# Attention values with the probabilities stationary, and six PSUM banks in the last stage

**Trace summary.** One profiled execution on the slowest core, in us unless ns is written; L12 is line 12 of the kernel. 1 busy time (PEld: TensorE's weight loads), 2 busy tenths in 40 slices (PEclk: granted clock), 3 DMA queues, 4 the chain that ended last, 5 costly groups with the idle time before them and its releaser, 6 DMA issues.

```text
span 3662.9 us, 55172 instructions; the slowest of 8 cores (3638.7 to 3662.9 us)
## 1 busy us (share of the span) xinstructions
PE 3139.9 (86%) x17501; PEld 1445.4 (39%) x17840; DVE 1634.3 (45%) x3034; ACT 2103.7 (57%) x2701; POOL 670.9 (18%) x729
## 2 busy tenths in 40 slices
PE   5899999999886888688988988998667999989895
PEld 3444444344332444334434434433233444444442
DVE  8433332333543666554444444434244444444442
ACT  4566666666684555455656566678433555555635
POOL 3312211211201333321121121121011001020202
PEclk9999999999998899899999999999888999999998
DMA  7100100000343333142243233225564002020202
GB/s 220 53 18 16 34 21 13 28 21 21 85 73 115 105 116 110 47 111 85 78 104 84 75 97 81 71 79 159 167 215 155 1 19 74 1 92 1 92 1 81
DMA packets 182674, 276.40 MB, mean 75 GB/s; under 512 B 25600, under 2 KB 124032, under 8 KB 182400
## 3 DMA queue, kind: packets, MB, share of 16 engines
q1 hardware_dynamic: 182400, 272.85, 24.8%
HBM read 191.00 MB, written 81.79 MB: 74 GB/s over the span
## 4 chain that ended last, share of the span: by engine, by line
PE 60%; DVE 12%; issue 11%; ACT 8%; DMA 5%; POOL 2%; SPq 1%; DVEq 0%; POOLq 0%; ACTq 0%; another core or an unknown queue 0%
PE ps L684 59%; DMA ao<-ao 2%; ACT junk L424 2%; ACT pf L1138 1%; POOL xn L1743 1%; DMA out<-xf 1%; DVE kT L1452 1%; ACT yS L1237 1%; ACT lr L1127 1%; DVE hi L1519 1%; ACT lr L1128 1%; DMA rst<-woutT 1%; ACT pd L1144 1%; PE ps L692 1%; ACT yS L1263 1%
## 5 line engine op out<-in xcount | busy, mean ns | idle before, releaser
L1138 ACT ACTIVATE pf<-ps,negM 128x1024 bf16<-128x1024 f32 x896 | 978.6, 1111 | 502.7 <-PE ps L684 473.7
L684 PE MATMUL ps<-qT,kT 128*128 128x512 bf16 (+3 forms) x2207 | 631.2, 365 | 31.0 <-ACT pf L1138 13.3
L684 PE MATMUL ps<-xnT,wqk 128*128 128x512 bf16 x1990 | 582.0, 380 | 80.6 <-DVE kT L1452 35.2
L684 PE MATMUL ps<-pf,v 128*128 128x512 bf16 x1734 | 523.5, 381 | 4.0 <-issue 1.0
L684 PE MATMUL ps<-hT,W 128*128 128x512 bf16 x1508 | 356.8, 383 | 26.3 <-ACT yS L1263 23.2
L684 PE MATMUL ps<-wout,ao 128*128 128x512 bf16 x993 | 252.4, 409 | 94.0 <-DMA ao<-ao 75.2
L684 PEld LDWEIGHTS ps<-qT,kT 128*128 128x128 bf16 x2304 | 190.3, 98 | 339.6 <-issue 208.6
L684 PEld LDWEIGHTS ps<-xnT,wqk 128*128 128x128 bf16 x2048 | 188.9, 98 | 325.0 <-issue 141.1
L684 PE MATMUL ps<-wv,xnT 128*128 128x256 bf16 x2048 | 281.9, 275 | 22.3 <-DVE kq L1428 6.5
L1773 POOL TENSOR_SCALAR_AFFINE_SELECT pd<-pd 128x256 bf16<-128x256 bf16 x256 | 113.8, 445 | 914.9 <-ACT pd L1144 911.8
L1263 ACT ACTIVATE yS<-ps,bcol 128x512 bf16<-128x512 f32 x192 | 129.7, 679 | 248.7 <-PE ps L684 247.5
(11 more groups left out here) (175 smaller groups left out, 3976.4 us busy)
## 6 DMA issues: line engine op xcount, KB each, us to landing
xr<-x SPq DMA_DIRECT2D x64, 512.0 KB, 3.2
qw<-qwT SPq DMA_DIRECT2D x48, 512.0 KB, 4.8
sc<-scT SPq DMA_DIRECT2D x384, 64.0 KB, 3.7
stage<-wqkvT SPq DMA_DIRECT2D x40, 512.0 KB, 4.2
xp<-x SPq DMA_DIRECT2D x32, 512.0 KB, 5.9
ao<-ot SPq DMA_DIRECT2D x128, 128.0 KB, 2.1
ao<-ao SPq DMA_DIRECT2D x32, 512.0 KB, 7.4
x<-x SPq DMA_DIRECT2D x32, 512.0 KB, 4.2
```

What stands on the lines that cost most here:

```text
L684: return e.matmul(out, lhs, rhs, start=start, stop=stop, skip_group_check=True)
L1138: e.activation(M.pf[f % RF][:], M.pair(b), AF.Exp, bias=bias, scale=SCALE)._wait_ge(S.sm, n + 1).then_inc(S.ex)
```

**Old kernel.**

| what | value |
|---|---|
| median of 3 runs | 3679.63 us |
| the 3 runs | 3661.87, 3679.63, 3951.59 us |
| the profiled execution's own time | 3664.45 us |
| its span on the slowest core | 3662.9 us |
| spans of the 8 cores | 3638.7 to 3662.9 us |
| TensorE matmul busy | 3139.9 us (86%) |
| ScalarE busy | 2103.7 us (57%) |
| DVE busy | 1634.3 us (45%) |
| GpSimd busy | 670.9 us (18%) |
| chain that ended last | PE 60%, DVE 12%, issue 11%, ACT 8%, DMA 5% |

**Reference program.**

```python
sim = jnp.einsum('bihd,bjhd->bhij', q, k)
sim = jnp.where(causal_mask, neg, sim)
attn = jax.nn.softmax(sim, axis=-1)
out = jnp.einsum('bhij,bjhd->bihd', attn, v)
out = out.reshape(b, n, DIM_INNER)
return jnp.einsum('bnf,cf->bnc', out, w_out)
...
x = x + _layernorm(_L0_attn_ref(_layernorm(x, axis=-1), ...), axis=-1)
x = x + _layernorm(_L0_ffn_ref(_layernorm(x, axis=-1), L0_ffn_rhs), axis=-1)
x = x + _layernorm(_L1_attn_ref(_layernorm(x, axis=-1), ...), axis=-1)
x = x + _layernorm(_L1_ffn_ref(_layernorm(x, axis=-1), ...), axis=-1)
```

**Change tried.**

- The value product has the probabilities stationary, a 128x128 tile a time, and the values moving with 129 columns, the last a one. The output has the queries on the partitions and the sum of the probabilities beside it. The matmuls with ones, the split of sums, their spreading, and Ln and Exp are gone.
- At the end of 512 queries DVE takes reciprocals and multiplies, in two halves; TensorE turns four 128x128 tiles back, and ScalarE copies them out. The halves go round three banks.
- The output is stored as [256-token block, 128, head, token]; loads of it have rows of 4 KB a partition.
- In the output projection of layer 0 the order of some pieces is another.
- The last stage goes round six banks, its groups wait for their input tile by tile, and z has other buffers. The loads of W4 and W5 come later.

```diff
-        self.v = [P(f"v{i}", [128, 32, 256], BF16, "V", 16384 * i) for i in range(2)]
+        self.v = [P(f"v{i}", [128, 64, 130], BF16, "V", 16640 * i) for i in range(2)]
...
         return self.ps[:, b, :].bitcast(BF16)
 
+    def out(self, f, t):
+
+        if f % 2 == 0:
+            return self.zf[t][:]
+        return self.zh[f][t][:] if t < 2 else self.zf[t - 2][:]
+
+    def o(self, hq, g):
+
+        return self.ps[:, 4 + (2 * hq + g) % 3, 0:260].rearrange("p (a b) -> p a b", a=2)
...
-            e.dma_start(out=heads[hq // 8, :, 512 * (hq % 8):512 * (hq % 8) + 512], in_=M.ot[hq % 2][:]).then_inc(od[hq % 2], 16)
+        if i - 5 in QEND:
+            hq = QEND[i - 5]
+            e.wait_ge(S.ex, NRING * l + RING_T[hq] + 1)
+            e.dma_start(out=heads[2 * (hq % 8):2 * (hq % 8) + 2, :, hq // 8, :].rearrange("r p t -> p r t"),
+                        in_=M.ot[hq % 2][:].rearrange("p (r t) -> p r t", r=2)).then_inc(od[hq % 2], 16)
 
 
 def load_heads(e, M, S, io, l, R):
 
     n = 16 * l + R
     need(e, S.zm, 2 * (n - 1))
-    e.dma_start(out=M.ao[R % 2][:], in_=io[f"ao{l}"].rearrange("h p t -> p h t")[:, :, 256 * R:256 * R + 256]).then_inc(
+    e.dma_start(out=M.ao[R % 2][:], in_=io[f"ao{l}"][R]).then_inc(
         (S.ap0, S.ap1)[R % 2], 16)
...
-    if kind == "L":
-        e.wait_ge(S.tt, 64 * l + arg + 1)
-        mm(e, M.bank(b), M.mean128[:], M.hi[arg % 2][:], True, True).then_inc(S.sm)
+    if kind == "T":
+        e.wait_ge(S.on, 2 * (64 * l + arg) + 2)
+        for s in range(4):
+            inst = e.transpose(M.turned(b)[:, tile_rows(s)], M.on[arg % 2][:, s, :], M.ident[:])
...
-    if first and hq >= 2:
-        if hq % 8 == 1:
-            e.wait_ge(S.oc, hq // 8)
-        else:
-            e.wait_ge(S.on, hq - 1)
-    v = M.v[(h // 2) % 2]
-    for c, (kc, p, off) in enumerate(parts(M, VALUE[i])):
-        inst = mm(e, M.bank(4 + hq % 2)[:, off:512], v[:, kc, 128 * (h % 2):128 * (h % 2) + 128], p,
-                  first and c == 0, last and c == 1)
-    if last:
-        inst.then_inc(S.sv)
-
-
-def pe_sums(e, M, S, l, i):
-
-    h, qt, form, k = VALUE[i]
-    j = i - 72 * h - q_first(qt)
-    steps = range(i - j % 4, i + 1)
-    if j < 4:
-        need(e, S.tt, 64 * l + 8 * h + qt)
-        if qt == 0:
-            for c in range(4):
-                mm(e, M.ps[32 * c:32 * c + 32, 6, :], M.zeros32[:], M.kT[h % 2][:, 0:512], True, False)
-    for n, s in enumerate(steps):
-        for c, (kc, p, off) in enumerate(parts(M, VALUE[s])):
-            x = 2 * n + c
-            inst = mm(e, M.ps[32 * (x % 4):32 * (x % 4) + 32, 6, off:512], M.ones32[:], p,
-                      j < 4 and x < 4 and qt > 0, i in QEND and x >= 2 * len(steps) - 4)
-    inst.then_inc(S.su)
+    tiles = parts(M, VALUE[i])
+    inst = None
+    for g in range(2):
+        todo = [(c, t, s) for c, t in enumerate(tiles) for s in (2 * g, 2 * g + 1) if 128 * s >= t[2]]
+        if first:
+            need(e, S.on, 2 * hq + g - 2)
+        for c, (kc, p, off), s in todo:
+            inst = mm(e, M.o(hq, g)[:, s % 2, 0:129], p[:, 128 * s - off:128 * s - off + 128],
+                      M.v[(h // 2) % 2][:, 2 * kc + h % 2, 0:129], first and c == 0 and s == 2 * g, kc == 4 * qt + s)
+        if form == "D" and g == k:
+            inst.then_inc(S.sv)
+    if form == "F":
+        inst.then_inc(S.su)
 
...
+def y_bank(y):
+
+    p = y % 80
+    return (4, 5, 6, 0, 1, 2)[p % 6] if p < 72 else 4 + p % 3
...
+    def ready(n, k, j):
+
+        if k in (2, 4):
+            e.wait_ge(S.de, 8 * second_ordinal(n - 2) + j + 1)
+        if k % 2 == 1:
+            e.wait_ge(S.yg, 8 * first_ordinal(n - 2) + j + 1)
...
-        if k in (2, 4):
-            e.wait_ge(S.de, 8 * (second_ordinal(n - 2) + 1))
-        if k % 2 == 1:
-            e.wait_ge(S.yg, 8 * (first_ordinal(n - 2) + 1))
         for oc in range(8):
             if k < 5:
                 y = y_groups(n) + oc
-                if y >= 3:
-                    first, count = Y_OWNER[y - 3]
+                if Y_BEFORE[y] is not None:
+                    first, count = Y_OWNER[Y_BEFORE[y]]
                     e.wait_ge(S.ae if first else S.de, count)
+                elif y >= 80:
+                    e.wait_ge(S.fz, 8 * (y // 80))
                 src = M.hT[g] if k % 2 == 0 else M.yS[s]
                 for j in range(NF):
-                    inst = mm(e, M.bank(4 + y % 3), M.W[k][:, j, tile_rows(oc)], src[:, j, :], j == 0, j == NF - 1)
+                    if oc == 0:
+                        ready(n, k, j)
+                    inst = mm(e, M.bank(y_bank(y)), M.W[k][:, j, tile_rows(oc)], src[:, j, :], j == 0, j == NF - 1)
                 inst.then_inc(S.yy)
...
-        if kind == "L":
+        if kind == "T":
             hq = 64 * l + arg
-            need(e, S.on, hq - 1)
-            e.activation(M.lr[hq % 2][:], M.bank(b), AF.Ln, scale=64.0)._wait_ge(S.sm, n + 1).then_inc(S.ex)
-            e.activation(M.lr[hq % 2][:], M.lr[hq % 2][:], AF.Exp, scale=-1.0)._wait_ge(S.ex, n + 1).then_inc(S.rn)
+            need(e, (S.od0, S.od1)[hq % 2], 16 * (hq // 2))
+            e.activation(M.ot[hq % 2][:], M.turned(b)[:, 0:512], AF.Copy)._wait_ge(S.sm, n + 1).then_inc(S.ex)
             continue
...
             if f >= RF:
-                e.wait_ge(S.su, 160 * l + F_BATCH[f - RF] + 1)
+                e.wait_ge(S.su, NFULL * l + f - RF + 1)
...
             e.activation(M.st("sd3", a - 6, 2), M.st("v3", a - 6, 2), AF.Sqrt).then_inc(S.m2)
         if R < 16:
             act_project(e, M, S, squares, 0, a)
+        first_head(R, 0)
+        if R < 16:
+            residual(a)
         if 3 <= R < 19:
             for t in (a - 6, a - 5):
                 e.wait_ge(S.x2, 32 + t + 1)
                 squares(e, M.x1[t % 8][:], M.st("ss4", t), S.o2, 32 + t + 1)
-        first_head(R, 0)
-        if R < 16:
-            residual(a)
-        if 3 <= R < 19:
             act_roots(e, M, S, 1, R - 3)
         if 2 <= R < 18:
             product(a - 4)
         if R < 16:
             act_project(e, M, S, squares, 0, a + 1)
             residual(a + 1)
+        first_head(R, 1)
         if 1 <= R < 17:
             for t in (a - 2, a - 1):
                 e.wait_ge(S.tp, t + 1)
@@ -1200,7 +1203,6 @@
         if R < 16:
             e.wait_ge(S.g1, R + 1)
...
-        if i - 3 in QEND:
-            hq = 64 * l + QEND[i - 3]
-            e.wait_ge(S.sv, hq + 1)
-            e.wait_ge(S.rn, hq + 1)
-            need(e, (S.od0, S.od1)[hq % 2], 16 * (hq // 2))
-            if hq % 8 == 7:
-                e.wait_ge(S.oc, hq // 8 + 1)
-            e.tensor_tensor(M.ot[hq % 2][:], M.oc[:] if hq % 8 == 7 else M.bank(4 + hq % 2), M.lr[hq % 2][:], ALU.mult).then_inc(S.on)
         if i < NSLOT:
             for g, kind, a, m in PLAN[l][0][2 * i] + PLAN[l][0][2 * i + 1]:
...
+        if i + 1 in QEND:
+            dve_normal(e, M, S, own, l, QEND[i + 1], 0)
         if i in QEND:
-            hq = 64 * l + QEND[i]
-            e.wait_ge(S.su, 160 * l + Q_BATCH[QEND[i]] + 1)
-            if hq >= 2:
-                e.wait_ge(S.sm, NRING * ((hq - 2) // 64) + RING_L[(hq - 2) % 64] + 1)
-            e.tensor_copy(M.hi[hq % 2][:], M.bank(6)).then_inc(S.hc)
-            e.scalar_tensor_tensor(M.hi[hq % 2][:], M.hi[hq % 2][:], M.lowrow[:], M.bank(6), ALU.mult,
-                                   ALU.add)._wait_ge(S.hc, hq + 1).then_inc(S.tt)
-            if hq % 8 == 7:
-                e.wait_ge(S.sv, hq + 1)
-                need(e, S.on, hq - 7)
-                e.tensor_copy(M.oc[:], M.bank(4 + hq % 2)).then_inc(S.oc)
+            dve_normal(e, M, S, own, l, QEND[i], 1)
         if l == 0 and i in (50, 55, 60):
             dve_bias(e, M, S, own, i // 5 - 10)
...
+def dve_normal(e, M, S, own, l, arg, g):
+
+    hq = 64 * l + arg
+    o = M.o(hq, g)
+    e.wait_ge(S.sv, 2 * hq + g + 1)
+    if hq >= 2:
+        e.wait_ge(S.sm, NRING * ((hq - 2) // 64) + RING_T[(hq - 2) % 64] + 1)
+    own(e.reciprocal(M.rr[:, 2 * g:2 * g + 2], o[:, :, 128]))
+    rr = M.rr[:, 2 * g:2 * g + 2].rearrange("p (a o) -> p a o", o=1).broadcast_to([128, 2, 128])
+    own.last(e.tensor_tensor(M.on[hq % 2][:, 2 * g:2 * g + 2, :], o[:, :, 0:128], rr, ALU.mult), S.on)
 
...
-        ("xr", [SEQ, D], F32, "Internal"), ("ao0", [H, 128, SEQ], BF16, "Internal"), ("ao1", [H, 128, SEQ], BF16, "Internal"),
+        ("xr", [SEQ, D], F32, "Internal"), ("ao0", [16, 128, H, 256], BF16, "Internal"), ("ao1", [16, 128, H, 256], BF16, "Internal"),
```

More of the change, by code:

```diff
@@ L46 @@
 QEND = {72 * h + q_first(qt + 1) - 1: 8 * h + qt for h in range(H) for qt in range(NQ)}
-BATCHES = [qt // 2 + 1 for qt in range(NQ)]
-def batch_of(h, qt, j):
-    return 20 * h + sum(BATCHES[:qt]) + j // 4
+NFULL = 56 * H
 def f_index(h, qt, k):
@@ L65, in ring_order @@
         if i - 2 in QEND:
-            out.append((i, "L", QEND[i - 2]))
+            out.append((i, "T", QEND[i - 2]))
     return out
@@ L273, in __init__ @@
```

(57 more changed lines are left out.)

58 lines of the change are left out of this document (16 added, 42 removed), and 2 rows, old and new, of the table SEMS.

**After the run.** Faster: a run takes 7.5% less time than it did.

The changed kernel took 3389.91 and 3393.60 us; the ratio to the kernel before is 0.9247, 95% interval 0.9186 to 0.9308, so it is faster by about 272 us.

The account below looks back on a forecast made before the run. TensorE was taken to bound attention in both layers. Attention 145, second output projection 40, last stage 35 and reordered stage of layer 0 10 make 230 us off 3662; forecast 3435 us, range 3360 to 3530.

Parts of the forecast that it names:

- the main cause: Attention of both layers: TensorE bounds it, busy about nine tenths in heads 0 to 6, so matmul time removed comes off.
- Net matmul time in attention: Attention of both layers: 235 us removed, 17.6 of it waits, against 69 us of matmul work added; 148 us net.
- The ones matmuls and the gaps around them: Attention: at least 288 batches of 0.55 us, 158 us; with shorter batches and drains, about 190 us removed.
- The value matmuls: Attention: 129-column matmuls at 56 to 60 ns add 30 + 10 = 40 us for 1152 slots.
- the slots on the diagonal: Attention, value product: a diagonal slot needs 580 ns against about 540, 10 us added.
- The rival, that weight loads don't hide behind 129 columns: Attention: 8448 matmuls take about 108 ns, not 58, adding 422 us, ending near 3850; chance of slower 0.04.
- Waits in attention: Attention: 17.6 us of waits for spreading the sums go; new waits for DVE's halves may cost 10.
- The term for the new halves: End of each 512 queries in attention: new waits for DVE's halves may cost 10 us.
- Head 7: Attention's last head, nearer ScalarE's bound, gives a little less: attention's gain is 145 us rather than 156.
- rows of 4 KB should save about 40: Second output projection: TensorE waits 61.9 us for loads of attention's output; longer rows save about 40.
- Stage between the layers: The reordered stage of layer 0 may give 10 us.
- Last stage: Last stage: waits at changes of item, 26.3 and 25.0 us, should fall by 35 us.

**Why the prediction was right in the whole and wrong in its parts.**

The prediction was 3435 us, 230 us off 3662, with a range of 3360 to 3530; the changed kernel took 3390 and 3394. The direction, the range and the main cause hold. The main cause is that TensorE bounds attention and has less to do there: its busy time in the two attentions fell by 144 us on one core, and with the attention alone changed the kernel took 0.951 of the time before (about 178 us off of the 272). The other stages were put at 40 + 35 + 10 = 85 us and gave 11.5 + 44.9 + 32.0 = 88; that these sums agree is luck, as each of the three terms was wrong and the errors cancel.

**Net matmul time in attention: held in the sum.** The prediction took out 235 us, 17.6 of it waits, and added 69 us of matmul work, so 148 us of TensorE's time net; 144 were measured. Inside it two terms were too large and in part offset each other. The ones matmuls and the gaps around them were put at 190 us. That is what they held: start to start, the 320 batches in the trace of the kernel before take 167 us, and 0.09 us ahead of each makes 29 more. It is not what came off: with their columns taken out the kernel took 90 us less, and TensorE's busy time fell by 115 us on core 1 (109 and 106 on cores 3 and 5). With the small matmul that was left given a 128-column stationary tile it fell by another 38 and 36 on cores 3 and 5, which makes 141 to 148, and the kernel took 23 to 26 us less. The value matmuls were put at 40 us more; at 56 ns each a full slot (256 keys by 512 queries) takes 0.45 us against 0.43, about 20 us in all. Of the 40, 10 stood for the slots on the diagonal, and there the sum itself was wrong: ten matmuls, 580 against 540 ns, are the work of two diagonal slots, so that it comes to 5. The rival, that weight loads don't hide behind 129 columns, fell: 56 ns is no more than the transposes before had taken. The Trainium skill, "TensorE: Matmul & The Clock Gate", section "Back-to-back issue gap", gives about 81 ns a matmul for a stream of weight loads and 128-column matmuls, and about 131 ns for 512 columns; the trace shows 56 and 215 ns, and the measurement decides.

**Waits in attention: missed, and the reason that the gain was larger.** The prediction took off 17.6 us of waits for the split sums, put on 10 for DVE's new halves, and 11 for head 7, which makes 3 us worse in all. TensorE's idle time fell by 35 us instead. The term for the new halves was about right (9.3 us of waits ahead of the transposes that turn the output back, against 10). What the prediction put at nothing was DVE: it looked at the work that went away and not at who stood behind it. DVE takes its instructions one after the other; at the end of each 512 queries it stood still until the spreading matmul and ScalarE's Ln and Exp were through, 3.07 us in one place of the trace, and the copies that free bank 7 for TensorE (the PSUM bank that the projections go through) stood behind it. With only that waiting taken out of the kernel before, and all the work left in, TensorE's idle time fell by 29 us and the attentions by 32. That alone does not explain the full change: TensorE's waits for DVE in the attentions, 132 us before, fell to 106 in that run and to 71 in the changed kernel, where new waits took part of their place (those for ScalarE's probabilities rose from 19 to 31 us). DVE's own work also fell there, by 121 us, as the splitting of the sums and the copies beside it were gone. No run took that work out alone, so how the rest divides is open.

**Head 7: less than the other heads, but not for nothing.** It gave 6.3 and 8.7 us in the two layers, against some 12 in each of heads 1 to 5. ScalarE has a hand in it: adding two 0.6 us operations after each 512 queries to the changed kernel gave 14.5 us back there, and next to nothing in heads 1 to 5. As they are twice the ScalarE time that the change took off, the relief itself is worth at most that and by estimate about half.

**Second output projection: the step "rows of 4 KB should save about 40" failed.** The stage got 11.5 us shorter, of which 4.4 came back when the layout alone was undone. The loads still landed late (median of the 16 loads in that stage, after, in us from issue to landing; it was 8.1 before):

```profile
ao<-ao SPq DMA_DIRECT2D x16, 512.0 KB, 7.4
```

TensorE still waited 46.2 us for them on the slowest core, and 39.5 on core 0, where it had waited 61.9. The wait was taken for the price of short rows, while the landing got only 0.7 us shorter, and with the short rows put back alone it was 0.2 to 0.7 us longer on four cores. What the rest of the wait is made of (the time of issue, the other transfers) was not tested.

**Stage between the layers: 32 us in place of 10.** TensorE's largest wait there before (1120 to 1565 us):

```profile
PE ps L692 <- POOL xn L1743: 68.0, 32, 9.2
```

and its waits after (1036 to 1444 us):

```profile
PE ps L686 <- DVE z L1580: 34.2, 15, 8.1
PE ps L686 <- DVE x L1573: 14.5, 6, 3.6
...
PE ps L694 <- POOL xn L1748: 8.2, 2, 8.0
```

So before, TensorE waited 68.0 us in 32 places for GpSimd's `xn`. With the turning of `xn` moved behind the quantised product this became 8.2, and 34.2 us of new waits for DVE came in its place. That the new order is the cause is shown by two runs: with the old order and the attention new the stage took 439.0 us, and with the new order and the old DRAM layout 405.7. The prediction had no rows of this stage behind its 10 us; it was a guess.

**Last stage: 45 us in place of 35.** The largest waits before (2820 to 3663 us), 63.2 us together:

```profile
PE ps L684 <- ACT yS L1237: 24.4, 20, 2.3
PE ps L684 <- ACT yS L1263: 23.2, 16, 3.4
PE ps L684 <- DVE zf L1711: 15.6, 4, 3.9
```

and after (2592 to 3390 us), 32.5 together:

```profile
PE ps L686 <- DVE sqb L1701: 15.1, 19, 2.3
PE ps L686 <- ACT yS L1239: 11.9, 20, 0.9
PE ps L686 <- ACT yS L1265: 5.5, 4, 1.6
```

That is 30.7 us. The other 14 fit the clock: on the slowest core the granted clock of the 100 us stretches from 2900 to 3600 us was 0.95 to 0.98 of 2.4 GHz before, and it is 1.00 in every one from 2600 to 3300 us after. Here is one of each (columns: stretch, busy us of PE, PEld, DVE, ACT and POOL with their instructions, clock, DMA share, GB/s), with TensorE busy 92.5 and then 95.5 us of the 100:

```profile
3100.00:3200.00 100.00, 92.52 (x427) 41.85 (x434) 43.39 (x78) 53.13 (x72) 0.00 (x0) 0.98 0.00 1
```

```profile
3100.00:3200.00 100.00, 95.53 (x487) 44.53 (x485) 44.15 (x81) 66.55 (x92) 19.01 (x8) 1.00 0.23 77
```

On the other cores the mean before was 0.97 to 0.98. Over some 700 us that would make 14 to 19 us by estimate; this was read from the rows and not tested by a run. Nor were the six banks, the waits tile by tile and the new buffers tried apart from each other. The old last stage under the new attention took 844.7 us, so the 45 us are this part's own.

**What stays open.** The single runs don't add up to the attention's 183 us: 90 for the ones matmuls' columns, 23 to 26 for the change of form, 32 for DVE's standing, at most 14.5 for ScalarE in head 7, 27 for the spreading matmuls (128 of 0.215 us, not taken out in any run), less 20 for the values and 28 for the turning back, make at most about 140. Taken out one at a time, matmul time turns into waits (29 us with the ones matmuls alone); taken out together with what caused those waits it may not. That, and DVE's lighter own work, are candidates for the missing 43 us or more; neither was measured.

**What to carry to other kernels.**

When a matmul's result is needed by row as well as its row sums, put the operand to be summed on the stationary side and a column of ones beside the moving one: the sums cost one column in 129, instead of matmuls of their own. When a chain across engines is removed, price not only its work but also what stands behind it in the queue of each engine that it passes through. Before a wait for a DMA is put down to its row length, compare the landing time with the wait: here 0.7 us less in the landing of each of 16 loads could not give 40 us.

**What the runs showed of the hardware.**

- A weight load of 128 columns costs next to nothing behind a matmul of 129 columns: 8 pairs in 0.45 us, 56 ns each, where 129 columns at 2.4 GHz are 54 ns, though the weight loads are busy 97 ns each in the records.
- A lone matmul of 16 columns with a 32-column stationary tile among 128-column ones costs 0.21 us of TensorE's time, and 0.03 us with a 128-column tile (medians of 320). The Trainium skill, "TensorEngine Tiling (Array Packing)", section "Key Properties", says that changing the tiling mode drains the engine; the trace agrees, with 0.18 us for the way in and out.
- On the slowest core the last stage ran at 0.95 to 0.98 of the 2.4 GHz clock while TensorE stood 63 us in its three largest waits, and at 1.00 with half of these. That the waits are the cause was not tested.
